# A new order of the stages in all five engine programs of a four-layer transformer kernel

## The edit

Only the numbers given to `in_order` are changed, in all five programs; no stage, wait, buffer or instruction is added or removed. The lists make 30 calls for the DMA queue, 91 for GpSimd, 167 for ScalarE, 223 for TensorE and 206 for VectorE, numbered from 0. In the DMA queue's list the rows of tiles 2 and 3 come ahead of the first keys, and the second keys behind the weights. GpSimd begins with the normalisation's statistics, and clears its buffers later. VectorE takes the first tile's high queries ahead of the keys' low part. Of the 26 calls of `keep_warm`, the last five are now at 38, 40, 42, 50 and 56 and not up to 30. The diff, cut to its core:

```diff
--- before.py
+++ after.py
@@ -492,19 +492,19 @@
...
-(rows_in, (0, 1, 3)),
-(keys_in, (2, 5)),
+(rows_in, (0, 1, 2)),
+(keys_in, (3, 7)),
...
-(weights_in, (6, 8, 10)),
-(context_in, (7,)),
-(head_query, (9, 13, 19, 22)),
+(weights_in, (5, 8, 9)),
+(context_in, (6,)),
+(head_query, (10, 15, 20, 22)),
...
-(late_in, (15,)),
+(late_in, (16,)),
...
-(tables_in, (14,)),
-(bias_in, (16,)),
-(rope_swapped, (12,)),
-(rope_keys, (20,)),
+(tables_in, (12,)),
+(bias_in, (13,)),
+(rope_swapped, (14,)),
+(rope_keys, (19,)),
...
@@ -725,34 +725,34 @@
...
-(zero_corners, (0, 8, 12)),
-(bias_zero, (1,)),
-(rstd(g, ln1), (2, 3, 4, 10)),
-(a_qnlow, (5, 11, 16)),
-(zero_values, (6,)),
-(a_values, (7, 9, 15, 18)),
-(a_keys_late, (14, 17)),
...
-(router_weights, (36,)),
...
-(f_xbias, (34, 35, 47, 49)),
...
-(f_round, (37, 40, 46, 52)),
-(l_keys, (32, 27, 33)),
...
-(b2_parts, (24, 42, 44)),
...
-(l_clow(0), (59, 64, 68, 73)),
-(l_clow(1), (60, 65, 69, 74)),
...
+(zero_corners, (7, 10, 13)),
+(bias_zero, (8,)),
+(rstd(g, ln1), (0, 1, 2, 5)),
+(a_qnlow, (3, 9, 12)),
+(zero_values, (4,)),
+(a_values, (6, 15, 17, 21)),
+(a_keys_late, (11, 16)),
...
+(router_weights, (45,)),
...
+(f_xbias, (36, 39, 40, 48)),
...
+(f_round, (33, 37, 43, 47)),
+(l_keys, (27, 19, 31)),
...
+(b2_parts, (51, 55, 57)),
...
+(l_clow(0), (59, 64, 69, 72)),
+(l_clow(1), (60, 65, 70, 73)),
...
-(e_low(0), (76, 81, 85, 88)),
...
+(e_low(0), (77, 81, 85, 88)),
...
@@ -993,52 +993,52 @@
...
-(normalise(a, ln1, a_qh), (1, 2, 4, 10)),
-(k_high, (0, 6)),
...
-(absolute_sum, (8, 15, 21)),
...
-(u_out, (18, 36, 53, 68)),
-(v_out, (22, 39, 55, 71)),
...
-(l_keys_high, (56, 69)),
...
-(w2_high, (121, 134)),
...
-(e_silu(0), (124, 139, 150, 161)),
...
+(normalise(a, ln1, a_qh), (0, 1, 5, 10)),
+(k_high, (2, 9)),
...
+(absolute_sum, (7, 13, 20)),
...
+(u_out, (23, 35, 54, 68)),
+(v_out, (25, 38, 58, 73)),
...
+(l_keys_high, (55, 70)),
...
+(w2_high, (119, 123)),
...
+(e_silu(0), (125, 135, 147, 157)),
...
@@ -1509,57 +1509,57 @@
...
-(keep_warm, (0, 1, 2, 3, 4, 5, 6, 7, 8, 9, 10, 11, 12, 13, 14, 15, 16, 17, 18, 19, 20, 22, 24, 27, 29, 30)),
-(a_trans, (21, 25, 38, 59)),
-(a_pass1(0), (23, 32, 47, 65)),
...
-(a_weighted(0), (42, 54, 76, 90)),
...
-(u_product, (48, 78, 98, 111)),
-(v_product, (58, 82, 100, 115)),
...
-(e_combT, (181, 187, 200, 209)),
-(e_spread(0), (185, 193, 204, 213)),
...
-(e_outp(2), (196, 206, 219, 222)))
+(keep_warm, (0, 1, 2, 3, 4, 5, 6, 7, 8, 10, 11, 16, 17, 18, 20, 21, 22, 23, 24, 26, 27, 38, 40, 42, 50, 56)),
+(a_trans, (9, 14, 32, 51)),
+(a_pass1(0), (12, 29, 43, 65)),
...
+(a_weighted(0), (36, 54, 71, 89)),
...
+(u_product, (60, 80, 98, 112)),
+(v_product, (64, 81, 102, 116)),
...
+(e_combT, (183, 192, 202, 211)),
+(e_spread(0), (186, 194, 208, 214)),
...
+(e_outp(2), (197, 207, 218, 222)))
...
@@ -1903,66 +1903,66 @@
...
-(init_warm, (1,)),
-(sums1, (2, 4, 10, 21)),
...
-(a_qhigh, (9, 13, 25, 30)),
-(a_qnlow, (11,)),
-(k_low, (8, 27)),
-(a_keys_high, (15, 16)),
...
-(ternary_round, (38, 46, 54)),
-(a_final, (35, 50, 57, 71)),
-(sums2, (39, 59, 61, 72)),
...
-(wb_low, (48, 70, 89, 115)),
...
-(f_xround, (58, 74, 82, 95)),
...
-(l_zero, (112,)),
...
-(l_keys_low, (84, 102)),
...
-(b2_rows, (131,)),
...
-(e_route, (171, 180, 189, 196)),
...
-(e_scale(0), (184, 191, 197, 201)),
...
+(init_warm, (2,)),
+(sums1, (1, 5, 8, 9)),
...
+(a_qhigh, (10, 14, 20, 32)),
+(a_qnlow, (12,)),
+(k_low, (16, 27)),
+(a_keys_high, (18, 24)),
...
+(ternary_round, (40, 47, 51)),
+(a_final, (34, 50, 63, 72)),
+(sums2, (36, 53, 66, 77)),
...
+(wb_low, (49, 69, 93, 111)),
...
+(f_xround, (59, 70, 83, 92)),
...
+(l_zero, (104,)),
...
+(l_keys_low, (102, 105)),
...
+(b2_rows, (184,)),
...
+(e_route, (168, 179, 190, 196)),
...
+(e_scale(0), (185, 191, 198, 201)),
```

More of the change, by code:

```diff
@@ L752, in _ @@
-                (rstd(g, ln4), (63, 70, 72, 78)),
+                (zero_corners, (7, 10, 13)),
[5 more added lines that the diff above has]
+                (a_keys_late, (11, 16)),
+                (bias_scale, (18,)),
+                (bias_parts, (20, 23, 26)),
+                (router_weights, (45,)),
+                (rstd(g, ln2), (22, 25, 29, 35)),
@@ new lines, in _ @@
+                (f_rparts, (24, 28, 34, 38)),
+                (b2_scale, (32,)),
+                (f_xbias, (36, 39, 40, 48)),
+                (zero_blocks, (14, 30)),
+                (f_round, (33, 37, 43, 47)),
+                (l_keys, (27, 19, 31)),
+                (rstd(g, ln3), (41, 44, 50, 52)),
+                (l_values, (46, 42, 49)),
+                (b2_parts, (51, 55, 57)),
+                (l_plow(0), (53, 56, 61, 66)),
+                (l_plow(1), (54, 58, 62, 67)),
+                (l_clow(0), (59, 64, 69, 72)),
@@ L753, in _ @@
+                (l_clow(1), (60, 65, 70, 73)),
+                (rstd(g, ln4), (63, 68, 74, 76)),
                 (e_comb, (71, 75, 80, 84)),
-                (e_low(0), (76, 81, 85, 88)),
-                (e_low(1), (77, 82, 86, 89)),
+                (e_low(0), (77, 81, 85, 88)),
+                (e_low(1), (78, 82, 86, 89)),
                 (e_low(2), (79, 83, 87, 90)))
@@ L1018, in _ @@
[L1018 to L1028, removed]
@@ L1039, in _ @@
-                (e_high(0), (140, 148, 156, 163)),
-                (e_high(1), (142, 151, 158, 164)),
-                (e_high(2), (145, 153, 160, 166)))
+                (normalise(a, ln1, a_qh), (0, 1, 5, 10)),
+                (k_high, (2, 9)),
+                (a_qevac, (4, 6)),
+                (gates, (3,)),
+                (absolute_sum, (7, 13, 20)),
+                (a_nmax, (8, 16, 24, 36)),
+                (a_exps(0), (11, 18, 27, 39)),
+                (a_exps(1), (12, 19, 28, 40)),
@@ new lines, in _ @@
+                (a_exps(2), (14, 21, 31, 42)),
+                (a_exps(3), (15, 22, 37, 45)),
+                (a_oevac, (17, 26, 41, 49)),
+                (u_out, (23, 35, 54, 68)),
+                (v_out, (25, 38, 58, 73)),
+                (ternary_out, (30, 33, 44)),
+                (wa_high, (29, 43, 61, 75)),
+                (wb_high, (32, 48, 64, 79)),
+                (normalise(a, ln2, f_tr), (34, 46, 53, 62)),
+                (f_xevac, (47, 52, 60, 66)),
+                (f_silu(0), (50, 56, 63, 72)),
@@ new lines, in _ @@
+                (f_silu(1), (51, 57, 65, 74)),
+                (f_hevac, (59, 67, 76, 82)),
+                (l_keys_high, (55, 70)),
+                (normalise(a, ln3, l_tr), (69, 77, 85, 93)),
+                (l_tevac, (71, 80, 87, 96)),
+                (l_qevac(0), (78, 84, 92, 99)),
+                (l_qevac(1), (81, 88, 95, 105)),
+                (l_nmax, (89, 94, 102, 112)),
+                (l_values_high, (83, 86)),
+                (l_exps(0), (90, 98, 107, 116)),
+                (l_exps(1), (91, 101, 109, 118)),
@@ new lines, in _ @@
+                (w1_high, (97, 108)),
+                (l_revac(0), (100, 110, 120, 130)),
+                (l_revac(1), (103, 111, 121, 131)),
+                (l_chigh(0), (104, 113, 122, 132)),
+                (l_chigh(1), (106, 115, 124, 134)),
+                (w2_high, (119, 123)),
+                (normalise(a, ln4, e_tr), (114, 126, 136, 144)),
+                (e_tevac, (117, 129, 140, 150)),
+                (e_tanh, (128, 138, 148, 156)),
+                (e_silu(0), (125, 135, 147, 157)),
@@ L1043, in _ @@
+                (e_silu(1), (127, 139, 149, 161)),
+                (e_ctev, (137, 145, 155, 159)),
+                (e_silu(2), (133, 141, 153, 165)),
+                (e_high(0), (142, 151, 158, 163)),
+                (e_high(1), (143, 152, 160, 164)),
+                (e_high(2), (146, 154, 162, 166)))
         @block.tensor
@@ L1532, in _ @@
[L1532 to L1551, removed]
@@ L1562, in _ @@
-                (e_outp(2), (196, 206, 219, 222)))
+                (keep_warm, (0, 1, 2, 3, 4, 5, 6, 7, 8, 10, 11, 16, 17, 18, 20, 21, 22, 23, 24, 26, 27, 38, 40, 42, 50, 56)),
+                (a_trans, (9, 14, 32, 51)),
+                (a_pass1(0), (12, 29, 43, 65)),
+                (a_pass1(1), (13, 30, 47, 69)),
+                (a_pass1(2), (15, 34, 53, 72)),
+                (a_pass1(3), (19, 39, 58, 75)),
+                (a_maxT, (25, 41, 61, 79)),
+                (a_scores(0), (28, 46, 66, 82)),
@@ new lines, in _ @@
+                (a_scores(1), (31, 48, 67, 83)),
+                (a_scores(2), (33, 52, 70, 85)),
+                (a_scores(3), (35, 57, 73, 88)),
+                (a_weighted(0), (36, 54, 71, 89)),
+                (a_weighted(1), (37, 55, 77, 90)),
+                (a_weighted(2), (44, 62, 78, 91)),
+                (a_weighted(3), (45, 63, 84, 94)),
+                (scale_sums, (59,)),
+                (u_product, (60, 80, 98, 112)),
+                (v_product, (64, 81, 102, 116)),
+                (a_outT, (49, 76, 87, 96)),
@@ new lines, in _ @@
+                (a_product, (68, 86, 104, 118)),
+                (b_product, (74, 92, 108, 121)),
+                (f_trans, (93, 99, 105, 111)),
```

(149 more changed lines are left out.)

48 lines of the change are left out of this document (removed).

## The program it belongs to

```python
# x: (64, 64, 256), ctx_512: (64, 64, 64)
x = x + tanh(g_xattn[0]) * L0_xattn(_layernorm(x), ctx_512, ctx_512)   # 32 query heads, 8 key heads, head size 8
x = x + tanh(g_ffn[0]) * L0_ffn(_layernorm(x), ...)      # bit_linear: rows rounded to 127 steps, weights to -1, 0, 1
x = x + tanh(g_xattn[1]) * L1_xattn(_layernorm(x), ctx_512, ...)       # 16 heads, latent keys of 64, rope
x = x + tanh(g_ffn[1]) * L1_ffn(_layernorm(x), ...)      # 8 experts of 176, the best 2 of each row

# bit_linear
scale_x = 127.0 / clip(max(abs(x), axis=-1), 1e-05)
x_dq = clip(round(x * scale_x), -128, 127) / scale_x
w_dq = clip(round(w / gamma_w), -1, 1) * gamma_w         # gamma_w = mean(abs(w))
# L1_xattn
q_r = ((x @ Wq.T) @ w_kc_q) @ W_qr                       # per head; k_r = rope(ctx) @ W_kr
out = ((softmax(q_r @ k_r.T) @ rope(ctx)) @ w_kc_kv.T) @ Wo.T
# L1_ffn
scores = x @ gate_w.T + gate_b + bias                    # top 2 of 8, softmax over the two
y = einsum('teh,edh->ted', silu(einsum('td,ehd->teh', x, w1) + b1), w2) + b2
```

## Where the time went without the edit

| | before |
|---|---|
| time, median of 3 (lowest to highest) | 164.29 us (164.18 to 165.05) |
| profiled execution: time | 164.73 us |
| its span (slowest core, 2) | 162.9 us |
| spans of the eight cores | 159.9 to 162.9 us |
| TensorE's products busy | 138.5 us (85%), 1964 instructions |
| VectorE busy | 124.0 us (76%), 278 instructions |
| ScalarE busy | 114.2 us (70%), 218 instructions |
| GpSimd busy | 94.6 us (58%), 161 instructions |
| chain that ended last | PE 38%, DVE 24%, POOL 16%, issue 10%, ACT 6%, DMA 3% |

### Profiler output for the unedited kernel

How to read it: one execution, slowest core, us unless ns; L and a number is a source line. 1 busy time by engine, 2 the same in 40 slices (tenths; PEclk the granted TensorE clock), 3 DMA queues, 4 the chain that set the end, 5 groups by cost and what they waited for, 6 DMA issues and landing times.

```text
span 162.9 us, 5009 instructions; the slowest of 8 cores (159.9 to 162.9 us)
## 1 busy us (share of the span) xinstructions
PE 138.5 (85%) x1964; PEld 100.7 (62%) x1964; DVE 124.0 (76%) x278; ACT 114.2 (70%) x218; POOL 94.6 (58%) x161
## 2 busy tenths in 40 slices
PE   2976769768949997999699999879998889997993
PEld 1334327434524454658498888748878787897982
DVE  6294986978995998979958689986999986493321
ACT  3338798698976867577569989875878682848720
POOL 2357470419667975599610727878367565749530
PEclk9997899999996999999999999999999999999999
DMA  4899999999998100000075700000000000000010
GB/s 99 177 311 305 264 393 237 296 393 223 280 231 230 42 4 0 0 4 2 4 249 153 314 0 4 4 0 2 4 4 2 4 0 4 32 6 32 0 36 32
DMA packets 6807, 17.84 MB, mean 109 GB/s; under 512 B 1832, under 2 KB 3368, under 8 KB 6016
## 3 DMA queue, kind: packets, MB, share of 16 engines
q1 hardware_dynamic: 6784, 17.52, 37.2%
HBM read 16.99 MB, written 0.52 MB: 107 GB/s over the span
## 4 chain that ended last, share of the span: by engine, by line
PE 38%; DVE 24%; POOL 16%; issue 10%; ACT 6%; DMA 3%; SPq 0%; DVEq 0%; POOLq 0%; ACTq 0%
PE bank L1291 6%; PE bank L1506 5%; POOL arena L212 3%; DMA arena<-in_keys 3%; PE bank L1463 3%; PE bank L1404 3%; DVE arena L1847 2%; POOL arena L599 2%; DVE xs L1688 2%; PE bank L1392 2%; PE bank L1229 2%; PE bank L1309 2%; DVE arena L1650 1%; PE bank L1133 1%; POOL arena L716 1%
## 5 line engine op out<-in xcount | busy, mean ns | idle before, releaser
L212 POOL TENSOR_TENSOR arena<-arena,half 128x1 f32<-128x1 f32 x16 | 11.5, 716 | 22.0 <-DVE arena L201 22.0
L1463 PE MATMUL bank<-arena,w1T 128*128 128x128 f16 x264 | 16.4, 219 | 0.7 <-ACT arena L980 0.5
L1506 PE MATMUL bank<-w2T,arena 128*128 128x256 f16 x132 | 15.5, 272 | 0.7 <-POOL arena L708 0.7
L1463 PEld LDWEIGHTS bank<-arena,w1T 128*128 128x128 f16 x264 | 15.0, 98 | 1.4 <-issue 1.4
L708 POOL TENSOR_TENSOR arena<-arena 128x512 f16<-128x512 f32 (+1 forms) x12 | 12.0, 1015 | 4.8 <-ACT arena L992 4.8
L1664 DVE TENSOR_REDUCE arena<-bank 128x8 f32<-128x512 f32 x16 | 11.0, 688 | 4.6 <-PE bank L1133 4.5
L1506 PEld LDWEIGHTS bank<-w2T,arena 128*128 128x128 f16 x132 | 12.7, 98 | 2.4 <-POOL arena L708 1.0
L980 ACT ACTIVATE arena<-bank,late 128x128 f32<-128x128 f32 x44 | 12.6, 370 | 0.8 <-PE bank L1463 0.6
L1879 DVE SCALAR_TENSOR_TENSOR arena<-arena,bank 128x512 f32<-128x512 f32 (+1 forms) x12 | 7.7, 640 | 7.1 <-PE bank L1484 4.7
L724 POOL TENSOR_TENSOR arena<-arena 128x512 f16<-128x512 f32 x8 | 10.0, 1262 | 5.0 <-ACT arena L926 4.8
L1291 PE MATMUL bank<-arena,wA 128*128 128x128 f16 x192 | 12.4, 220 | 0.2 <-issue 0.2
(11 more groups left out here) (213 smaller groups left out, 382.8 us busy)
## 6 DMA issues: line engine op xcount, KB each, us to landing
arena<-in_w SPq DMA_DIRECT2D x3, 1024.0 KB, 13.7
arena<-in_Wq SPq DMA_DIRECT2D x3, 512.0 KB, 12.2
arena<-in_Wo SPq DMA_DIRECT2D x3, 512.0 KB, 16.1
arena<-in_w1T SPq DMA_DIRECT2D x1, 1408.0 KB, 6.5
arena<-in_w2T SPq DMA_DIRECT2D x1, 1408.0 KB, 6.5
halves<-in_halves SPq DMA_DIRECT2D x1, 1280.0 KB, 18.2
arena<-in_Cq SPq DMA_DIRECT2D x3, 384.0 KB, 12.3
arena<-in_Dq SPq DMA_DIRECT2D x3, 192.0 KB, 12.6
```

The source lines that it names most:

```text
L212: g.tensor_tensor(ln.rs[:, p, :], ln.ve[:, p, :], half[:, :], ALU.pow).then_inc(ln.rstd, 1)
L1463: last = pe.matmul(bank[HID4[(p + c) % 2]][:, (j - j0) * P:(j - j0 + 1) * P], w1T[:, wp, k, j * P:(j + 1) * P], xT4[:, p, xp, k, :], start ...
L1506: last = pe.matmul(bank[OUT4[t]][:, 0:D], hs[:, p, hp, j * P:(j + 1) * P], w2T[:, wp, j, :], start=False, stop=(j == EB - 1 and n == 2))
```

## Forecast, written ahead of the run

The prediction took VectorE and GpSimd lengthening each other as what the change could relieve, with TensorE nearly full in the middle. From 164.3 us it took 2.3 us and added 1.0 us: 163.0 us, range 159.8 to 166.2 us.

## Measured

Run time went down by 4.3%.

The new order takes 157.82 us, the median of 4 runs (156.77 to 159.49), against 164.27 us before in 4 runs. The ratio is 0.957, with a 95% interval of 0.949 to 0.964: 4.3% faster, 6.5 us by the medians and 7 us by the ratio. The ratio leaves out executions in which the cores of one die were slowed, and three of the four new ones behind the median are such, so it is the better of the two figures.

The account below looks back on a forecast made before the run.

Parts of the forecast that it names:

- such stretches: VectorE instructions lengthened beside GpSimd: excess of lines 1650, 1688 and 1849, 3.4 us, with line 1847 5.8 us in all.
- Stretches as the source: VectorE and GpSimd lengthen each other in attention and expert layer; two fifths of 5.8 us given back, 2.3 us.
- TensorE is nearly full in the middle: Between 80 and 100 us TensorE is busy 19.79 of 20.00 us, so VectorE's gain there is not given back.
- the prediction's list of idle places: TensorE's 24.4 us of idle time were placed at the head, around 110 and 130 us, and at the end.
- The head "counted as nothing": At the head, first keys stop holding up VectorE's first tiles but load behind two more tiles' rows; counted as nothing.
- One microsecond for the products that nobody reads: Five of TensorE's 26 unread products now lie between real ones at places 38 to 56; charged 1.0 us.
- The way to the other side: GpSimd clears corners at place 7, holding back head loads; with five exposed products about 166.5 us; slower by over 0.5%: 0.28.

Follow-up runs that it names:

- the two half-changes at the head: Old kernel with the new order at the head for VectorE and GpSimd alone: 1.042; for TensorE, ScalarE and the DMA queue alone: 1.063 of the kernel before.

## Looking back

### Why the prediction was wrong

The main cause of the measured 7 us is the order itself: in the old order an engine often stood with a stage at the head of its list whose input was late, while stages behind it, TensorE's next products among them, could have run. With the new order TensorE's idle time in the span fell from 24.4 to 17.7 us. Nearly half of the gain is shown by a single kernel, the new order with three stages between the first attention and the feed-forward layer put back where they had been: it took 0.976 of the time before instead of 0.957, 3.2 us more (by the two intervals 1.3 to 5.1 us), and ScalarE stood 2.23 us there for statistics of tile 2 while the activations of tile 0 waited behind. With the head as before and all behind it new the kernel measured 0.986, with the head alone new 0.990. For the other half the cause is read from the traces and not shown by a run. The same three moves made in the old order gave nothing (1.010, 1.000 to 1.021): a place is worth its wait only where the rest of the order can use the time.

- **Direction and size.** Forecast were 163.0 us with a range of 159.8 to 166.2 us; measured 157.82 us. The direction was right, the gain was five times as large as forecast.
- **"The change can only give back such stretches, and idle time", and then a sum with stretches alone.** This is the step that failed. The prediction added up 5.8 us of stretched VectorE instructions on the chain and took two fifths. It had no term for what a stage at the head of a queue costs while it waits, although the diff moves little else, and although 24.4 us of idle time and 10% "issue" stood in the page.
- **Stretches as the source.** They exist: GpSimd's masked keys ran from 21.27 to 23.17 us, and VectorE's copy that normally takes 0.43 us ran from 21.59 to 23.45 us beside it. The Trainium skill ("SBUF — State Buffer", section "SBUF: two separate sides") calls the port pair that VectorE and GpSimd share an exclusive lock: between a GpSimd instruction and certain ones of VectorE, the second waits for the whole of the first. This trace agrees: the copy ended 0.28 us after GpSimd's instruction. But with the old order kept and those long instructions cut in four, the time was 1.003 (0.998 to 1.008) of before, though what VectorE's instructions of the first 50 us took beyond the shortest of their kind fell from 5.1 to 2.9 us, nearly to the 2.6 us of the new order. The cutting has a price, some 2.6 us of busy time on VectorE, so this alone does not settle it. The kernel with three stages put back does, for its 3.2 us: there the two engines are stretched as little as in the whole change (10.1 against 9.8 us in the first 100 us). And in the expert layer's routing the four small instructions take 8.9 us in both kernels, while the section from the third layer's last sum to the end became 2.6 us shorter. There the new order did not shorten the stretches; it moved work so that the chain no longer runs through them.
- **"TensorE is nearly full in the middle, so what VectorE gains there is not given back."** Read from one stretch, 80 to 100 us with 19.79 of 20.00 us busy. Between 60 and 80 us it had 17.73 us, and has 20.00 us now; from 45 to 80 us it stood idle for 4.7 us, which the prediction's list of idle places leaves out. The feed-forward layer, from its first activation to its last sum, gave 2.6 us. Before, GpSimd's rounding for that layer stood behind its own preparations for the later layers, 5.2 us of the chain on every core; after, they are off the slowest core's chain. With five GpSimd stages for the last layer moved out of this layer in the old order, and one VectorE sum moved behind its neighbour, the layer became 1.2 us shorter (the kernel 5.0% slower, by the bias copy of the last point below).
- **The head "counted as nothing".** Up to the copy of the first tile's transposed rows the two profiles have 47.8 and 44.6 us, 0.6 us of it at the first tile's queries already; three other kernels with the same new head had 45.1, 45.3 and 46.6 us there, so it gave 1 to 3 us. The new order there alone, with the old one behind it, measured 0.990 (0.984 to 0.996).
- **One microsecond for the products that nobody reads.** On the chain of the slowest core they are 1.21 us before and 2.86 us after, of which the five late ones have 0.54 us. But on five of the eight cores they are 7.2 to 7.8 us before, and on seven of eight 0.5 us after. Before, 21 of them stood ahead of TensorE's first real product, which started right behind them at 10.0 us in the mean of the cores; after, with nine ahead, it starts at 8.2 us, and the first scores at 10.7 instead of 11.7 us. So moving them was no charge but part of the head's gain, if anything; no run moved them alone.
- **The way to the other side.** GpSimd did clear the corners at 12.8 instead of 0.7 us and the first head loads were issued at 13.1 instead of 5.9 us. Nothing waited for it: the first group's folded weights came at 30.8 instead of 33.4 us. The mechanism itself, one stage ahead of data that come later, is real and large, only not in this order: it appears as soon as lists from two orders are mixed. With the new lists of VectorE and GpSimd alone at the head, GpSimd stood 5.27 us for biases that the old DMA list loads late, and the time was 1.042 of before. With the new order up to the end of the feed-forward layer, a copy of bias rows for the last layer held VectorE 2.33 us for a GpSimd stage that had moved, then took 2.14 us instead of 0.22 us beside a GpSimd subtraction, and of a lead of 7.6 us at that point the next layer lost 6.5 us: 1.007.

What stays open: how the 2.6 us of the feed-forward layer and the 1 to 3 us of the head divide. Stretching fell there too: what VectorE's and GpSimd's instructions took beyond the shortest of their kind went from 6.6 to 4.1 us between 50 and 100 us and from 9.1 to 5.7 us before that, and no run separates it from the order. The run that carried the new order through that layer with the bias copy in its new place was not made.

The third layer became slower, 44.9 for 42.7 us. In the profile after, TensorE is busy 7.07 of 10 us there and its clock falls to half within that stretch. Over all executions, cores that kept the full clock had a median span of 150.6 us with the new order (15 spans) and 160.4 us with the old (128 spans), 9.8 us apart; part of that is lost again in the cores where the clock fell, and the slowest core sets the time.

### What to carry to other kernels

In programs of fixed order, look first for the stage that waits at the head of a list while its neighbour is ready: the timeline of that engine shows it as idle time before a line, with the other engine's line as releaser, and a swap is worth up to that time if the next section can use it (here three moves gave 3.2 us in one order and nothing in the other). An order is one object across all engines: the two half-changes at the head cost 4% and 6%, and a stage moved late on one engine needs its consumer moved on the other. Count stretched instructions only where the chain runs through them after the change as well.

### What the runs showed of the hardware

In this case a stretch of VectorE moved and did not vanish: beside GpSimd's long subtractions the same four small instructions, called four times each, took 8.9 us in both kernels (8.9 to 9.1 us over the cores), with 1.07 us on one of them before and 0.78 us on another after.

Idle time of TensorE had a price beyond itself, and not the same one on every core. In a stretch with 2.74 us busy out of five on the slowest core (before), or 7.07 out of ten (after), the granted clock fell from 1 to half, for 3.4 us in six of eight cores before and for 6.8 us in four of eight after. In the new kernel cores 4 and 5 were both busy for 2.89 us of the five between 100 and 105 us; on core 4 the clock then fell, on core 5 it did not, and they ended at 153.4 and 150.6 us. The cores that kept the full clock took 150.3 to 150.6 us, the others 152.7 to 155.0 us.
